# Attention and mixture of experts: ScalarE writes eight of twelve score masks into the banks, the values move to the scores' banks, and the first batch's norms go to ScalarE

### What does this kernel compute?

```python
mod = (silu(c) @ wmod).reshape(4, 6, 1, 256)
sa, ca, ga, sb, cb, gb = (mod[:, i] for i in range(6))
ga = (2 * (ga >= 0) - 1) * maximum(abs(ga), 0.25)      # gb in the same way
h = layernorm(x) * (1 + ca) + sa                       # x: 4 x 256 x 256, f32
# attention: 16 heads of 128, 4 key/value heads, rotary q and k
allowed = (j <= i) & (j > i - 129)
scores = where(allowed, q @ k.T / sqrt(128), -inf)
x = x + ga * (softmax(scores) @ v) @ wo
h = layernorm(x) * (1 + cb) + sb
x = x + gb * moe(h)       # 64 experts, 6 per token, SwiGLU, and one shared expert
```

### Which lines change?

ScalarE writes the mask of the score tiles 0 to 6 and 9 of each batch into the bank; TensorE then only adds the scores. The other four keep the mask matmul. The values go through two `work` banks in place of `pj` banks, projection 5 moves ahead of score 0, and the transposes are written as matmuls with a start flag at the first only. In batch 0, ScalarE normalises the rows of batches 1 to 3, scales them after the transpose and copies the modulation out; GpSimd makes the bias for that and the signs and sizes of the two gates, after its last normalisation.

```diff
+WORK_V = [0, 1]
+WORK_SCORE = [2, 3, 4, 5, 6, 7, 11, 12, 13, 17, 18, 19]
+WORK_TRANS = [8, 9, 10, 14, 15, 16, 20, 21, 22, 23, 24, 25]
+WORK_USES = 28
+MASK_ACT = [0, 1, 2, 3, 4, 5, 6, 9]
...
+            def gate_signs(m):
+                pool.wait_ge(mod_taken, m + 1)
...
+                step.done(nc.gpsimd.tensor_scalar(sign, gate, 0.0, 2.0, ALU.is_ge, ALU.mult))
+                step.done(nc.gpsimd.tensor_scalar(sign, sign, -1.0, None, ALU.add))
+                step.done(nc.gpsimd.tensor_tensor(size, gate, sign, ALU.mult))
+                step.done(nc.gpsimd.tensor_scalar(size, size, 0.25, None, ALU.max))
+                nc.gpsimd.tensor_tensor(gate, size, sign, ALU.mult).then_inc(mod_rows, 1)
...
                 normalise(b, 3)
+                if not tail:
+                    gate_signs(0)
+                    gate_signs(1)
...
+            def mask(b, s):
+                n = WORK_SCORE[s]
+                need(act, *work_release(b, n - 4))
+                dst = work[n % 4][:]
+                if s % 3 == 0:
+                    ins = nc.scalar.activation(dst.rearrange("p (h k) -> p h k", h=GROUP),
+                                               mask_s[:, 1].unsqueeze(1).to_broadcast([P, GROUP, P]), ACT.Copy)
...
+                ins.then_inc(mask_in, 1)
...
+            def first_apply(b):
+                act.wait_ge(bias1, 2 * b)
+                act.wait_ge(xt_full, b)
+                for t in range(b * BT, b * BT + BT):
+                    last = nc.scalar.activation(xn_s[:, t % BT, :], x_s[:, t, :], ACT.Identity,
+                                                bias=first_bias[:, t:t + 1], scale=first_rstd[:, t:t + 1])
...
+                mask(b, 0)
+                mask(b, 1)
+                mask(b, 2)
+                mask(b, 3)
                 if not tail:
                     split_high(4)
                 swap(b, 4)
+                swap(b, 5)
                 exps(b, 0)
-                swap(b, 5)
+                mask(b, 4)
+                if not tail:
+                    first_apply(1)
                 exps(b, 1)
                 exps(b, 2)
                 swap(b, 6)
+                mask(b, 5)
...
+                mask(b, 6)
                 swap(b, 8)
...
                 exps(b, 8)
+                mask(b, 9)
                 take_probs(b, 1)
...
             def score(b, s):
-                need(pe, *work_release(b, WORK_SCORE[s] - 4))
                 dst = work[WORK_SCORE[s] % 4]
+                if s in MASK_ACT:
+                    pe.wait_ge(mask_in, len(MASK_ACT) * b + MASK_ACT.index(s) + 1)
+                else:
+                    need(pe, *work_release(b, WORK_SCORE[s] - 4))
+                    if i == 0:
+                        mm(dst[:].rearrange("p (h k) -> p h k", h=GROUP), ident_b,
+                           mask_b[:, 1, :, 1].unsqueeze(1).to_broadcast([P, GROUP, P]), start=True, stop=True)
```

More of the change, by code:

```diff
@@ L45 @@
 LOW_DVE = [1, 2, 3, 4, 5, 6, 7, 8, 9]
[L48 to L55, removed]
+PJ_ROPE = [0, 1, 2, 3, 4, 5, 6, 7, 8, 9]
+PJ_MIX = [(10, 11), (12, 13), (14, 15), (16, 17)]
+PJ_USES = 18
+WORK_V = [0, 1]
[3 more added lines that the diff above has]
+MASK_ACT = [0, 1, 2, 3, 4, 5, 6, 9]
 IN_LOOP = ["h_t", "logits", "gu0", "gu1", "key_t", "gu2", "down"]
@@ L211, in bass_adaln_attention_moe @@
         first_rstd = sb("first_rstd", [P, TT])
+        first_bias = sb("first_bias", [P, TT])
         mv = sb("mv", [P, BT, 2])[:]
@@ L240, in bass_adaln_attention_moe @@
                                                          sem("in_mod"), sem("in_ident"))
+        mask_in = sem("mask_in")
         in_rope, in_mask, in_tail = sem("in_rope"), sem("in_mask"), sem("in_tail")
@@ L250, in bass_adaln_attention_moe @@
             sem("ce_ready"), sem("silu_c"), sem("mod_mm"), sem("modt_mm"), sem("mod_rows"), sem("modt_ready"))
-        pre_step = sem("pre_step")
+        pre_step, sign_step, bias1, mod_taken = sem("pre_step"), sem("sign_step"), sem("bias1"), sem("mod_taken")
         zero_ready, sentinels = sem("zero_ready"), sem("sentinels")
@@ L261, in bass_adaln_attention_moe @@
             sem("cos_done"), sem("swap_done"), sem("sin_done"), sem("rope_first"), sem("rope_rest"))
-        v_hi, v_out, mix_hi, mix_out = sem("v_hi"), sem("v_out"), sem("mix_hi"), sem("mix_out")
+        v_full, v_hi, v_out, mix_hi, mix_out = sem("v_full"), sem("v_hi"), sem("v_out"), sem("mix_hi"), sem("mix_out")
         max_done, exp_done, rinv_done = sem("max_done"), sem("exp_done"), sem("rinv_done")
@@ L294, in pj_release @@
                 return swap_done, 10 * b + PJ_ROPE.index(n) + 1
-            if n in PJ_V:
-                return v_out, 2 * b + PJ_V.index(n) + 1
             g = [n in m for m in PJ_MIX].index(True)
@@ L303, in work_release @@
                 return work_release(b - 1, n + WORK_USES)
+            if n in WORK_V:
+                return v_out, 2 * b + WORK_V.index(n) + 1
             if n in WORK_SCORE:
                 return exp_done, 12 * b + WORK_SCORE.index(n) + 1
+            if n not in WORK_TRANS:
+                return work_release(b, n - 4)
             return trans_out, 12 * b + WORK_TRANS.index(n) + 1
@@ L379, in load_slot @@
                 load_down(u, g)
-            sp.wait_ge(mod_rows, 4)
+            sp.wait_ge(mod_taken, 2)
+            sp.wait_ge(mod_rows, 2)
             sp.dma_start(mod_d, modr_s).then_inc(mod_stored, 16)
@@ L442, in first_norm @@
                 nc.gpsimd.tensor_tensor(first_rstd[:, tiles], first_var[:, tiles], half[:], ALU.pow).then_inc(rstd1, 1)
+                if b > 0:
+                    pool.wait_ge(rstd1, b + 1)
+                    nc.gpsimd.tensor_tensor(first_bias[:, tiles], first_mv[:, tiles, 0], first_rstd[:, tiles],
+                                            ALU.mult).then_inc(bias1, 1)
+                    pool.wait_ge(bias1, 2 * b - 1)
+                    nc.gpsimd.tensor_scalar(first_bias[:, tiles], first_bias[:, tiles], -1.0, None, ALU.mult)\
+                      .then_inc(bias1, 1)
+            def gate_signs(m):
+                pool.wait_ge(mod_taken, m + 1)
+                need(pool, mod_rows, m)
+                step = Steps(pool, sign_step, 4 * m)
+                gate = modr_s[:, 3 * D * m:3 * D * m + D]
+                sign, size = modq_s[:, 0], modq_s[:, 1]
+                step.done(nc.gpsimd.tensor_scalar(sign, gate, 0.0, 2.0, ALU.is_ge, ALU.mult))
+                step.wait()
+                step.done(nc.gpsimd.tensor_scalar(sign, sign, -1.0, None, ALU.add))
+                step.wait()
+                step.done(nc.gpsimd.tensor_tensor(size, gate, sign, ALU.mult))
+                step.wait()
+                step.done(nc.gpsimd.tensor_scalar(size, size, 0.25, None, ALU.max))
+                step.wait()
+                nc.gpsimd.tensor_tensor(gate, size, sign, ALU.mult).then_inc(mod_rows, 1)
             def split_low(k, cols=slice(None)):
@@ L559, in values @@
             def values(b, t):
-                act.wait_ge(pj_full, PJ_USES * b + PJ_V[t] + 1)
-                nc.scalar.activation(v_s[:, 0, t, :], pj[PJ_V[t] % 2][:], ACT.Copy).then_inc(v_hi, 1)
+                act.wait_ge(v_full, 2 * b + t + 1)
+                nc.scalar.activation(v_s[:, 0, t, :], work[WORK_V[t] % 4][:], ACT.Copy).then_inc(v_hi, 1)
+            def mask(b, s):
[6 more added lines that the diff above has]
+                else:
+                    ins = nc.scalar.activation(dst.rearrange("p (h k) -> p h k", h=2),
+                                               mask_s[:, 0:2].rearrange("p m k -> p (m k)").unsqueeze(1)
+                                               .to_broadcast([P, 2, 2 * P]), ACT.Copy)
+                ins.then_inc(mask_in, 1)
             def exps(b, s):
@@ L600, in shared_tanh, with first_take, take_modulation @@
                   .then_inc(eg_ready, 1)
+            def first_apply(b):
[4 more added lines that the diff above has]
+                                                bias=first_bias[:, t:t + 1], scale=first_rstd[:, t:t + 1])
+                last.then_inc(xn_ready, 1)
+            def first_take(b):
+                act.wait_ge(xt_full, b + 1)
+                xt = post[:].rearrange("p (c s) -> p c s", c=DC)
+                for c in range(DC):
+                    last = nc.scalar.activation(h_all[:, c, b * SEQ:(b + 1) * SEQ], xt[:, c], ACT.Identity,
+                                                bias=modt_s[:, 0, c, b:b + 1], scale=modt_s[:, 1, c, b:b + 1])
+                last.then_inc(xt_free, 1)
+            def take_modulation(m):
+                act.wait_ge(mod_mm, m + 1)
+                if m == 0:
+                    last = nc.scalar.activation(modr_s[:, 0:2 * D], post[0:BATCH, :], ACT.Copy)
+                else:
+                    nc.scalar.activation(modr_s[:, 2 * D:3 * D], post[0:BATCH, 0:D], ACT.Identity, bias=1.0)
+                    last = nc.scalar.activation(modr_s[:, 3 * D:4 * D], post[0:BATCH, D:2 * D], ACT.Copy)
```

(78 more changed lines are left out.)

### What does the profiler show before the change?

One profiled execution on the slowest core, in us unless ns is written; L12 is line 12 of the kernel. 1 busy time (PEld: TensorE's weight loads), 2 busy tenths in 40 slices (PEclk: granted clock), 3 DMA queues, 4 the chain that ended last, 5 costly groups with the idle time before them and its releaser, 6 DMA issues.

```text
span 393.1 us, 7680 instructions
## 1 busy us (share of the span) xinstructions
PE 365.6 (93%) x2647; PEld 295.7 (75%) x2647; DVE 270.1 (69%) x572; ACT 195.0 (50%) x562; POOL 171.7 (44%) x146
## 2 busy tenths in 40 slices
PE   8889899898999999899999999799997899999994
PEld 4766677697887899788889979588875466666663
DVE  3889788968877775887677598867588553443344
ACT  3755966343866724386672448756311233333330
POOL 2688763526846242684524279633101722210003
PEclk8999999999999999999999999899999899999998
DMA  7990001000000001000000100494687599999943
GB/s 260 385 345 5 2 0 57 0 3 0 3 0 3 32 2 53 0 0 0 17 16 0 56 0 3 153 378 182 258 297 285 171 384 369 355 358 353 358 129 108
DMA packets 21044, 52.86 MB, mean 134 GB/s; under 512 B 3124, under 2 KB 10004, under 8 KB 21016
## 3 DMA queue, kind: packets, MB, share of 16 engines
q1 hardware_dynamic: 19288, 49.22, 35.5%
q0 software_dynamic: 768, 2.62, 2.2%
q10 hardware_dynamic: 960, 0.66, 0.6%
HBM read 50.11 MB, written 2.38 MB: 134 GB/s over the span
## 4 chain that ended last, share of the span: by engine, by line
PE 53%; DVE 24%; ACT 9%; issue 7%; POOL 3%; DMA 1%; DVEq 0%; ACTq 0%; SPq 0%; POOLq 0%
PE bank L1380 9%; PE bank L1577 7%; PE bank L1308 6%; PE bank L1618 5%; PE bank L1365 5%; ACT area L573 4%; PE bank L1399 3%; PE bank L1338 3%; DVE mixing L857 3%; DVE split_s L863 2%; PE bank L1632 2%; PE bank L1354 2%; DVE area L822 2%; DVE nmax L835 2%; DVE weights L816 2%
## 5 line engine op out<-in xcount | busy, mean ns | idle before, releaser
L573 ACT ACTIVATE area<-bank,nmax 128x128 f32<-128x128 f32 (+1 forms) x128 | 52.3, 421 | 27.0 <-DVE nmax L835 26.5
L1308 PE MATMUL bank<-h_cur,weights 128*128 128x256 f32 x456 | 62.6, 289 | 2.5 <-DVE mixing L851 1.0
L1308 PEld LDWEIGHTS bank<-h_cur,weights 128*128 128x128 f32 x456 | 57.0, 190 | 7.8 <-DVE mixing L851 2.9
L473 POOL TENSOR_TENSOR area<-area,rinv 128x512 f32<-128x512 f32 x32 | 37.2, 1181 | 44.9 <-DVE rinv L841 44.9
L460 POOL TENSOR_TENSOR rotation<-rotation 128x512 f32<-128x512 f32 x24 | 31.9, 1334 | 56.1 <-ACT rotation L550 55.6
L1380 PE MATMUL bank<-weights,split_s 128*128 128x256 f32 x384 | 50.1, 285 | 2.4 <-DVE split_s L863 2.2
L1380 PEld LDWEIGHTS bank<-weights,split_s 128*128 128x128 f32 x384 | 47.2, 191 | 4.8 <-issue 4.2
L835 DVE TENSOR_REDUCE nmax<-bank 128x2 f32<-128x512 f32 (+1 forms) x48 | 32.4, 681 | 10.4 <-PE bank L1338 8.6
L1365 PE MATMUL bank<-mixing 128*128 128x512 f32 x144 | 38.3, 411 | 0.3 <-DVE mixing L857 0.3
L822 DVE TENSOR_TENSOR area<-bank,rotation 128x512 f32<-128x512 f32 x40 | 27.4, 684 | 13.4 <-PE bank L1308 12.4
L525 POOL DMA_INDIRECT area<-rows_d,tok_i x16 | 16.7, 1041 | 43.9 <-DVE w_slot L1188 27.2
(11 more groups left out here) (158 smaller groups left out, 686.6 us busy)
## 6 DMA issues: line engine op xcount, KB each, us to landing
slots<-in_w_gate SPq DMA_DIRECT2D x11, 704.0 KB, 10.1
slots<-in_w_up SPq DMA_DIRECT2D x11, 704.0 KB, 12.1
slots<-in_w_down_a SPq DMA_DIRECT2D x11, 512.0 KB, 12.1
slots<-in_w_down_b SPq DMA_DIRECT2D x22, 96.0 KB, 13.4
rotation<-in_w_gate SPq DMA_DIRECT2D x3, 704.0 KB, 11.0
rotation<-in_w_up SPq DMA_DIRECT2D x3, 704.0 KB, 12.5
slots<-in_wq SPq DMA_DIRECT2D x4, 512.0 KB, 10.4
slots<-in_wo SPq DMA_DIRECT2D x4, 512.0 KB, 10.4
```

Source lines behind the costliest of these rows:

```text
L473: nc.gpsimd.tensor_tensor(probs, probs, rinv[:, g % 2, GROUP:].unsqueeze(2).to_broadcast([P, GROUP, P]), ALU.mult).then_inc(norm_far, 1)
L573: last = nc.scalar.activation(dst[:, g % 2, h, :], scores[:, n * w:(n + 1) * w], ACT.Exp, bias=nmax[:, g % 2, col:col + 1], accum_out=psum ...
L1308: last = mm(dst[:, i * SEQ:(i + 1) * SEQ], by_feature(k)[:, u, c, h * HD:(h + 1) * HD], h_cur[:, v, c, :], start=(c == u == v == 0), stop= ...
```

### How long did it take before?

| | |
|---|---|
| time, median of 3 runs | 392.8 us (392.56 to 393.91) |
| profiled execution, time / span | 394.92 us / 393.1 us |
| granted TensorE clock, mean share | 0.983 |
| busy: TensorE, weight load | 365.6 us (93%), 295.7 us (75%) |
| busy: VectorE, ScalarE, GpSimd | 270.1 (69%), 195.0 (50%), 171.7 us (44%) |
| ScalarE 128x512 copy out of a bank (`take_probs`), mean | 602 ns, 48 times |
| VectorE in the chain that ended last | 24%, TensorE 53% |

### Faster or slower?

The edit cost 1.0% of the run time.

The kernel took 397.11 us (median of four runs, 396.97 to 398.12) against 393.33 us before (four runs, 392.56 to 393.91): a ratio of 1.0103, 95% interval 1.0075 to 1.0131. It is 1.0% slower; the forecast was 387.8 us. The profiled execution after took 397.14 us with a span of 395.3; the one before took 394.92, about 1.6 us above its median, so that the two spans differ by only 2.2 us.

The account below looks back on a forecast made before the run. TensorE was taken to set the pace in the middle batches, with VectorE as tight in batch 0. Terms 4.5 + 1.8 + 1 - 1 - 1.3 = 5 us off 392.8 gave 387.8 us, range 384.0 to 393.8.

Parts of the forecast that it names:

- The step that failed: End of batch 0: ten GpSimd operations ahead of batch 1's h use 5 to 7 us against 5 us slack, 1.3 us lost.
- Masks: All four batches: 32 mask matmuls left out free 7.4 us of TensorE; 4.5 us kept in batches 1 to 3, 1.8 in batch 0.
- 27.4 of 35 us for ScalarE: Middle batches: with 4.8 us of masks a batch added to 22.63 us busy, ScalarE still fits in the 35 us window.
- Norms: Batch 0: about 10 us off VectorE counted as 1 us gained, with 1 us given back for the fuller ScalarE.
- The strongest way to a slower kernel: Batch 0: ScalarE fills, exponentials come late, GpSimd operations delay batch 1 by 5 us, masks win nothing; about 396 us; slower 0.15.

### Why was the prediction wrong?

**Main cause of the slowdown.** Ten small GpSimd operations on the gates stand at the end of batch 0, ahead of GpSimd's making of batch 1's h. They took 10.1 us; TensorE stood idle for 6.15 us and then ran the first 24 matmuls of batch 1 with the granted clock at 0.50 for most of them, 5.07 us in place of 3.13. Together that is 8.1 us. Leaving out these operations alone took the kernel from 397.11 to 388.35 us, and adding ten like them to the kernel before took it from 393.37 to 399.13 us. ScalarE's fuller program is not the cause: ScalarE was busy for 218.3 us in the kernel that took 388.35 us, and for 218.8 in the one that took 397.11.

**The step that failed.** The prediction saw this queue and priced it at 1.3 us: ten operations at 0.5 to 0.7 us, 5 to 7 us, against about 5 us of slack. Leaving the ten out gave 8.8 us, so the term was 7.5 us too small, the slow clock behind the wait included. The price of one came from a single row, a 128x2 power of 0.69 us. The gate operations are 4x256: few partitions, but 256 elements along each. From start to start they took 10.08 us for ten, 1.0 us each, and lasted 0.71 to 1.20 us. The second step of the five, which adds -1 to 4x256 elements, had taken VectorE 0.28 us; it took GpSimd 0.85 to 0.86. The Trainium skill ("GPSIMD Engine Reference", the elementwise cycle accounting) gives about 2.6 cycles an element for two inputs and about 1 for VectorE; by its 1.2 GHz that is an estimate of 256 x 2.6 / 1.2 = 0.55 us before dispatch. The trace has 0.71 to 1.20 us for the two-input ones, the same way and larger. The slack itself was read a little short, from a row of the last mix that was cut off at 80 us: h was ready at 75.24 and TensorE took it at 81.09, so it was 5.85 us in the kernel before. With the ten operations added there TensorE waited 4.28 us.

**A second term was missing.** The slow clock behind the idle time, 1.9 us, was in no term of the sum. Nor was it in the sum that a shorter batch 0 shrinks the slack that hides GpSimd's operations. GpSimd came to them only 0.9 us earlier than it had ended its last normalisation before (71.53 against 72.41), while TensorE was ready for batch 1 3.4 us earlier (77.65 against 81.07).

**Masks: right in kind, too large.** That leaving a mask out frees 0.23 us of TensorE, and that ScalarE pays 0.6 us for it, is what the traces show. The prediction kept 6.3 of 7.4 us. Batches 1 and 2 each kept 0.8 us of 1.84 from the masks alone, and 1.0 us with the values and the new order. With the gate operations left out, the kernel with masks on TensorE took 389.54 us against 388.35 with them on ScalarE, a difference of 1.2 us that lies within the intervals. Part of the rest became waits: in batch 2 TensorE waited 2.1 us with the masks on ScalarE and 1.3 without. The prediction also set the masks of a whole batch, 4.8 us, against a window of 35 us, which is half a batch. Its 27.4 of 35 us for ScalarE met 27.75 in that window by luck, as the window falls on another part of batch 1 in the later kernel; over the whole of batch 2 ScalarE went from 38.99 of 68.44 us to 43.37 of 67.48.

**Norms: too small.** Taking VectorE's work away was put at 1 us gained and 1 us lost to ScalarE. In fact the last mix of batch 0 ended at 77.65 us in the kernel after, and at 81.07 in the one with masks and values alone and the norms on VectorE, as in the kernel before. Both lost 1.5 us to a slow clock near 23 us (24 matmuls there took 4.6 us in place of 3.1). So the norms' move gave nearly all of batch 0's gain, 3.4 us in these traces; by the medians without gate operations and with the norms on VectorE (388.35 and 390.61) it is 2.3 us. Without the gate operations the whole gain came to 5.0 us (393.37 to 388.35). That this is also the forecast total is luck: the parts forecast without the loss on GpSimd came to 6.3 us, and they were others.

**The other side was named.** The strongest way to a slower kernel was given as GpSimd's operations holding up batch 1 by 5 us, about 396 us. That hold-up is what happened, 6.15 us long; but it was tied to ScalarE being late, which was not needed, and slower got 15%.

**How the loss runs through the span.** Against before, the start of batch 1 is 2.71 us late, and after the slow matmuls TensorE is 4.64 us behind (88.70 against 84.06). The start of batch 2 is 3.6 us late (153.12 against 149.50), that of batch 3 2.7 us (220.60 against 217.94): the masks, the values and the new order win back about 1 us a batch.

### What carries over to other kernels?

Work taken off a busy engine for an idle one must be placed where that engine's own program has time: look at what stands next in its queue, and who waits for that. Price an operation by a row of the same engine with the same elements along a partition, not by the smallest row there is, and compare it with the slack as the change leaves it. If a long wait appears on TensorE, add the slow clock behind it to its length: behind 6.15 and 4.28 us it was 1.9 and 2.4 us here.

A kernel with the gate operations behind the h of batch 1, or back on VectorE with all else as in the kernel after, was not run.

### What was not expected of the hardware?

- A 4x256 operation on GpSimd, four partitions only, cost 1.0 us from start to start, and each lasted 0.71 to 1.20 us; a 128x2 power lasted 0.69 to 0.71 us.
- Short waits of TensorE can cost clock too. Behind 2.35 us of waiting the granted clock was 0.66 in the window from 22 to 27 us, and 24 matmuls took 4.6 us; behind 2.06 us, in one run, it was 1.00 and they took 3.11. But the length does not decide it alone: behind one and the same wait of 1.91 us, 12 matmuls took 4.5 us in three traces and 3.00 in three others. What decides was not found.
- Such falls go with the spread between runs of one kernel. The five runs without gate operations took 385.78, 387.79, 388.64, 389.03 and 388.35 us at mean granted clocks of 1.000, 0.995, 0.990, 0.983 and 0.982. That the clock makes the whole of the spread was not tested.
